# Histogram byte planes by wide two-source operations instead of narrow one-source operations

**Profiler page.** How to read it: one execution, slowest core, us unless ns; L and a number is a source line. 1 busy time by engine, 2 the same in 40 slices (tenths; PEclk the granted TensorE clock), 3 DMA queues, 4 the chain that set the end, 5 groups by cost and what they waited for, 6 DMA issues and landing times.

```text
span 866.5 us, 10594 instructions
## 1 busy us (share of the span) xinstructions
PE 586.0 (68%) x3796; PEld 372.0 (43%) x3796; DVE 505.1 (58%) x1434; ACT 249.2 (29%) x611; POOL 194.8 (22%) x228
## 2 busy tenths in 40 slices
PE   2677863830365696788667674255577469999996
PEld 2344543620244584677545463223446333333331
DVE  6987559810063774659354375686935655565654
ACT  3342202300031211022133321002354555455552
POOL 3000000677345312345436400200002500000000
PEclk8677575555565857678675565567579569999999
DMA  7000001100020000000011200300000000000000
GB/s 195 4 1 1 8 5 38 31 8 8 5 32 7 17 15 16 5 18 26 8 30 18 31 13 3 73 1 0 0 1 1 2 0 1 1 13 1 12 13 13
DMA packets 24956, 14.61 MB, mean 17 GB/s; under 512 B 13805, under 2 KB 22212, under 8 KB 24644
## 3 DMA queue, kind: packets, MB, share of 16 engines
q1 hardware_dynamic: 20292, 12.40, 5.6%
q0 software_dynamic: 4608, 1.48, 1.9%
HBM read 12.16 MB, written 1.71 MB: 16 GB/s over the span
## 4 chain that ended last, share of the span: by engine, by line
PE 53%; DVE 24%; issue 13%; ACT 5%; another core or an unknown queue 3%; DMA 1%; POOL 0%; SPq 0%; DVEq 0%; POOLq 0%
PE PS L1009 11%; PE PS L1183 7%; PE PS L1213 7%; DVE big L1640 4%; PE PS L1035 4%; PE PS L1192 2%; PE PS L904 2%; PE PS L895 2%; PE PS L877 2%; PE PS L1116 2%; PE PS L992 2%; DVE big L1684 2%; PE PS L867 2%; PE PS L856 2%
## 5 line engine op out<-in xcount | busy, mean ns | idle before, releaser
L539 POOL DMA_INDIRECT gs<-table_s_dram,idx x144 | 163.6, 1136 | 173.5 <-DVE val L1606 131.5
L1009 PE MATMUL PS<-big 128*128 128x128 fp8e4 x1024 | 101.1, 269 | 93.3 <-issue 80.8
L1009 PEld LDWEIGHTS PS<-big 128*128 128x128 fp8e4 x1024 | 86.3, 124 | 107.4 <-issue 93.4
L1640 DVE TENSOR_SCALAR big<-oute 128x256 int32<-128x256 int32 x256 | 59.5, 414 | 52.0 <-PE PS L1009 44.1
L1885 DVE TENSOR_TENSOR big<-big,PS 128x512 f32<-128x512 f32 x88 | 56.3, 683 | 49.2 <-PE PS L1192 49.2
L1183 PE MATMUL PS<-xq,keys 64*128 64x512 f32 x256 | 68.2, 650 | 6.0 <-ACT big L788 6.0
L1585 DVE TENSOR_TENSOR rsc<-PS,tmask 128x320 f32<-128x320 f32 (+4 forms) x18 | 8.0, 443 | 109.0 <-PE PS L980 82.8
L788 ACT ACTIVATE big<-PS,cols 128x512 f32<-128x512 f32 x88 | 53.4, 687 | 51.3 <-PE PS L1183 51.3
L1035 PE MATMUL PS<-w,xn 128*128 128x64 f32 x256 | 53.8, 379 | 0.0
L1035 PEld LDWEIGHTS PS<-w,xn 128*128 128x128 f32 x256 | 48.2, 281 | 5.9 <-issue 4.5
L992 PE MATMUL PS<-big,msg 128*120 128x276 bf16 (+49 forms) x218 | 41.8, 352 | 12.7 <-DVE big L1684 11.2
(11 more groups left out here) (317 smaller groups left out, 992.3 us busy)
## 6 DMA issues: line engine op xcount, KB each, us to landing
hiT<-rows_dram SPq DMA_DIRECT2D x12, 256.0 KB, 3.2
gs<-table_s_dram,idx POOLq DMA_INDIRECT x144
big<-in_L_ffn_edge_index_dram SPq DMA_DIRECT2D x1, 2048.0 KB, 11.1
big<-rows_dram SPq DMA_DIRECT2D x6, 256.0 KB
xq<-in_x_dram SPq DMA_DIRECT2D x2, 512.0 KB, 6.0
keys<-in_L_ffn_W_dram SPq DMA_DIRECT2D x2, 512.0 KB, 6.1
out_dram<-big SPq DMA_DIRECT2D x8, 128.0 KB, 2.4
dst_all<-in_L_ffn_W_dram SPq DMA_DIRECT2D x1, 512.0 KB, 7.6
```

Of the source, the lines that this page charges most:

```text
L539: nc.gpsimd.indirect_dma_start(gs[:, n % RB, j, :], None, table_s, bass.IndirectOffsetOnAxis(idx_s[:, c:c + 1], axis=0)).then_inc(sem(f"ro ...
L1009: ins = mm(count_acc, codes[:, 0, q, :], codes[:, 1, q, :], start=False, stop=False, skip_group_check=True)
L1640: V.tensor_scalar(planes[:, d, :, h, w], words[:, 2 * d + h, :], abs(6 - w), 0x40404040, ALU.logical_shift_left if w <= 6 else ALU.logical ...
```

**Starting point.**

- time, median of 3: 863.59 us (859.77 to 871.71)
- the profiled execution: time, span: 868.26 us, 866.5 us
- mean granted TensorE clock: 0.714
- PE (TensorE) busy: 586.0 us (68%)
- DVE (VectorE) busy: 505.1 us (58%)
- ACT (ScalarE) busy: 249.2 us (29%)
- POOL (GpSimd) busy: 194.8 us (22%)
- line 1009, histogram matmuls: 101.1 us busy, x1024; idle before them 93.3 us, of it 80.8 "issue"
- line 1640, planes: 59.5 us busy, x256; idle before them 52.0 us, of it 44.1 until TensorE's line 1009

**Reference program.**

```python
src = jnp.concatenate([edge_index[0], loops])
dst = jnp.concatenate([edge_index[1], loops])
e = leaky_relu(a_src[src] + a_dst[dst], negative_slope=0.2)
e_max = segment_max(e, dst, num_segments=M)
ee = exp(e - e_max[dst])
denom = segment_sum(ee, dst, num_segments=M)
alpha = ee / (denom[dst] + 1e-16)
msg = h[src] * alpha[:, :, None]
agg = segment_sum(msg, dst, num_segments=M) + b_gat
scores = layernorm(agg, ln_gamma, ln_beta).reshape(M, HEADS, NUM_EXPERTS).mean(1)
# top-2 experts of 4 by these scores; then attention and a second expert layer follow
```

**Modification.** The 32 plane operations of a chunk, each one source (256 words, shift by an immediate, AND with an immediate) become eight operations with two sources (1,024 words, shift by an immediate, AND with a tile of one column that is broadcast). The words of a chunk are laid out so that both digits and halves make one run, and the four shifts of ones become one operation of 1,024 words. The counts of semaphores follow.

```diff
         ones_i = sb("ones_i", [P, 1], I32)
+        mask_i = sb("mask_i", [P, 1], I32)
...
-        words = wide[:, NT * NE0 * C - 4 * HC:].bitcast(I32).rearrange("p (k n) -> p k n", k=4)
+        words = wide[:, NT * NE0 * C - 4 * HC:].bitcast(I32).rearrange("p (d n h) -> p d n h", d=2, h=2)
...
+            nc.gpsimd.memset(mask_i[:, :], 0x40404040).then_inc(sem("digit_rows"), 1)
...
-                pe.wait_ge(sem("planes_made"), 32 * (c + 1))
+                pe.wait_ge(sem("planes_made"), 8 * (c + 1))
...
-                    V.tensor_scalar(words[:, k, :], x, a, b, op0, *([op1] if op1 else [])).then_inc(sem("words_made"), 1)
-                dve.wait_ge(sem("words_made"), 8 * c + 4)
-                for k in range(4):
-                    V.tensor_tensor(words[:, k, :], ones_i[:, :].broadcast_to([P, HC]), words[:, k, :],
-                                    ALU.logical_shift_left).then_inc(sem("words_made"), 1)
-                dve.wait_ge(sem("words_made"), 8 * c + 8)
+                    V.tensor_scalar(words[:, k // 2, :, k % 2], x, a, b, op0, *([op1] if op1 else [])).then_inc(sem("words_made"), 1)
+                dve.wait_ge(sem("words_made"), 5 * c + 4)
+                flat = words[:, :, :, :].rearrange("p d n h -> p (d n h)")
+                V.tensor_tensor(flat, ones_i[:, :].broadcast_to([P, 4 * HC]), flat, ALU.logical_shift_left)\
+                    .then_inc(sem("words_made"), 1)
+                dve.wait_ge(sem("words_made"), 5 * c + 5)
                 if c >= 1:
                     dve.wait_ge(sem("planes_used"), c)
-                for d in range(2):
-                    for h in range(2):
-                        for w in range(8):
-                            V.tensor_scalar(planes[:, d, :, h, w], words[:, 2 * d + h, :], abs(6 - w), 0x40404040,
-                                            ALU.logical_shift_left if w <= 6 else ALU.logical_shift_right,
-                                            ALU.bitwise_and).then_inc(sem("planes_made"), 1)
+                every = mask_i[:, :].unsqueeze(1).broadcast_to([P, 2, 2 * HC])
+                for w in range(8):
+                    V.scalar_tensor_tensor(out=planes[:, :, :, :, w].rearrange("p d n h -> p d (n h)"),
+                                           in0=words[:, :, :, :].rearrange("p d n h -> p d (n h)"), scalar=abs(6 - w),
+                                           in1=every, op0=ALU.logical_shift_left if w <= 6 else ALU.logical_shift_right,
+                                           op1=ALU.bitwise_and).then_inc(sem("planes_made"), 1)
```

More of the change, by code:

```diff
@@ L478, in _ @@
                                     pattern=[[-1, P]], channel_multiplier=1).then_inc(sem("ident_made"), 1)
-            pool.wait_ge(sem("digit_rows"), 2)
+            pool.wait_ge(sem("digit_rows"), 3)
             at_digit = digit_row[:, :, :].rearrange("p a (h j w) -> p a h j w", h=2, j=4)
@@ L1056, in _ @@
             pe.wait_ge(sem("dparts_made"), 1)
-            pe.wait_ge(sem("digit_rows"), 3)
+            pe.wait_ge(sem("digit_rows"), 4)
             d_gather(0)
@@ L1661, in _ @@
                 row_hot(n)
-            dve.wait_ge(sem("digit_rows"), 3)
+            dve.wait_ge(sem("digit_rows"), 4)
             digit_planes(0)
```

**Predicted.** VectorE and TensorE take turns, so the planes' time lies on the path unless TensorE has other work. Planes +9 us on five chunks, shift of ones saving under 1 us: sum +8 us, 871 us, range 862 to 881.

**After the run.** Run time went up by 3.0%.

The kernel became slower: 888.64 us in the median of ten runs (885.95 to 891.66) against 864.37 us of before (856.33 to 871.71, ten runs). The ratio is 1.0305, with a 95% interval of 1.0273 to 1.0336. The profiled execution of after took 886.22 us, with a span of 884.4 us.

What follows compares the result with a forecast made beforehand.

Steps and rivals of the forecast that it cites:

- the price of the new operation: Plane operations on VectorE: 64 two-source operations of 1,024 words at 1.16 us each, 9.3 us a chunk, 1.9 us more.
- The overlap of some 60 ns: Plane operations on VectorE: each overlaps the next by some 60 ns, taking 1.22 us to an estimated 1.16 us.
- A start cost in each one-source operation: Old plane operations: 256 words in 232 ns, so faster per element than 1.04 ns, with a start cost in each.
- that the rest stays as it is: TensorE's histogram, line 1009: the +8 us sum has no term for a change in its length.
- the planes' growth, counted on five chunks: Planes, line 1640: on the path in some five chunks of eight, +9 us; slack of the other three swallows the rest.
- The strongest way to the other side: Histogram, line 1009: 216 fewer VectorE instructions shrink "issue" idle time (80.8 us) by a tenth or two; time near 856 us.
- VectorE and TensorE take turns at the planes: Planes of a chunk wait for TensorE's reads of the previous ones, TensorE for all planes; 4% of span, about 35 us.
- the slack of 4 us: Chunk at 308 us: planes end at 315.1 us while TensorE works on the expert layer until 319.15 us.
- The shift of ones: VectorE, mostly before the wait for TensorE: from 1.43 us to about 1.16 us, under 1 us saved on the path.
- The delay reached the end: After the histogram the chain goes on through the edge blocks; delay reaches the end, perhaps less a part swallowed by row waits.

**Why the prediction was wrong.**

The prediction said 871 us, with 862 to 881 us as the range and 0.16 for slower by over 2%; the kernel took 888.6 us, 3.05% more than before.

The planes are VectorE's operations at issue, in eight chunks. The histogram is TensorE's 128 matmuls a chunk that read them; a chunk's stretch is the time from the first of these matmuls to the last.

**The main cause.** The new plane operations have two sources and write only every eighth word, and together these doubled their time. They take 1.87 us each from start to start (119.7 / 64), 1.83 ns a word. The old operations, with one source, wrote the same strided words in 0.91 ns each (59.5 us for 65,536 words). The planes of a chunk went from 7.4 to 14.9 us, 60.2 us in all. With only the layout of the destination different, in runs of four adjacent words, the same two-source operation took 1,219 instead of 2,014 ns, the planes 73.4 us and the kernel 843.5 us. With only one source instead of two, still strided, the planes took 61.4 us and the kernel 859.2 us. With both differences the planes took 41.6 us and the kernel 813.0 us. So stride and second source each cost something alone, and both together twice what the old operations took.

Why the second source and the stride cost time, no trace shows.

**The step that failed: the price of the new operation.** The prediction took 1.04 ns a word from two-source operations on contiguous f32 tiles, and forecast 1.16 us each and 9.3 us a chunk. Both of those rows write adjacent words. The measured 14.9 us a chunk is 7.5 us more than before instead of 1.9 us. The forecast price was the right one for another layout: in runs of four it measured 9.2 us. The overlap of some 60 ns in it was an estimate; it was 144 ns with the stride (2,014 - 1,870) and 72 ns in runs of four (1,219 - 1,147). A start cost in each one-source operation did not show: from start to start they took 232 ns for 256 words and 959 ns for 1,024 (61.4 / 64). The rows of the old kernel held a hint that was not read: its strided plane operations of 256 words lasted 414 ns, and other one-source operations of 256 words, with a contiguous output, 287 ns.

```profile
L1629 DVE TENSOR_SCALAR oute<-dst_all 128x256 int32<-128x256 int32 x32 | 7.3, 287 | 0.0
```

It was no more than a hint, since from start to start the two are alike (59.5 / 256 = 232 ns and 7.3 / 32 = 228 ns).

**The step that failed with the other sign: that the rest stays as it is.** The prediction added the planes' growth, counted on five chunks, and took the histogram to be as long as before. In fact the stretches got shorter by 38 us (182.0 to 144.2 us for the same 1,024 matmuls), and this gave back more than half of the 60 us. The gaps in them come only with GpSimd's gathers: with the gathers replaced by fills of zeros, each stretch took 7.3 to 10.0 us in either kernel, and the change cost 54.5 us instead of 24 us. The strided one-source operations hold GpSimd (three gathers lasted 7.52, 7.88 and 7.06 us across the planes), so the gathers behind them came later, beside the histogram. The two-source operations let them go on during the planes, one every 1.8 to 1.9 us. Of the 144 gathers about 101 ran within the stretches before and 77 after; with one source and the stride kept it was 99, and the stretches added to 173 us. The three chunks in which a gather had been held gave back 27 of the 38 us. The other 11 us came from chunks in which none was held, and for them the reason is not shown; in the fourth, for example, the gathers began 4.6 us after the first matmul instead of 1.9 us.

Had the planes come out at the forecast 9.3 us, the time would have fallen to about 843 us, not risen to 871 us, as the kernel in runs of four shows with 9.2 us. The two errors had opposite signs and partly cancelled: that the miss was no more than 18 us is luck, since the second error alone would have made it 28 us.

Why the strided one-source operations held a gather is not shown. The 7.88 us of before lasted across all 32 operations of the chunk, not across one. Across the one-source operations in runs of four the gathers took 1.02 us, against mostly 0.94 us with no planes beside them, and followed one another every 1.3 us.

**The strongest way to the other side** was that the "issue" gaps shrink by a tenth or two because VectorE has 216 fewer instructions. The gaps did shrink, from 80.8 to 54.9 us, but mainly for another reason: with the same number of instructions and one source they were 76.2 us. The 25.9 us gained there are less than half of the 60.2 us that the planes lost.

**What was right.** VectorE and TensorE take turns at the planes, which are on the path. They grew so long that TensorE waited for them in eight chunks instead of five, and the slack of 4 us that the prediction had read in one chunk was gone. The shift of ones took 1.23 us a chunk (9.8 / 8) instead of 1.43 us, for a forecast of 1.16 us. The delay reached the end: planes and histogram together grew by 22.4 us (241.5 to 263.9) and the profiled span by 17.9 us.

What stays open is how a gather on GpSimd delays matmuls on TensorE. In the first chunk of before, single matmuls stand 2.8 us apart while gathers run one every 1.25 us:

```profile
200.56 0.26 PE L1009 MATMUL PS<-big 128*128 128x128 fp8e4 x1 [2.53 <-issue]
203.35 0.26 PE L1009 MATMUL PS<-big 128*128 128x128 fp8e4 x1 [2.54 <-issue]
```

```profile
201.13 0.94 POOL L539 DMA_INDIRECT gs<-table_s_dram,idx  x1 [0.30 <-issue]
202.37 0.94 POOL L539 DMA_INDIRECT gs<-table_s_dram,idx  x1 [0.30 <-issue]
```

Without gathers the histogram has none of these gaps. The traces do not show what the two share, and the gaps are not the histogram's alone: in the kernel with one source and runs of four, gathers that ran ahead of the first chunk's histogram stood beside gaps of 4.55 and 7.61 us at other matmuls.

**What to carry to other kernels.**

Price a VectorE operation by a row with the same number of sources and the same stride of the output. Where words can be permuted freely, try short runs of adjacent ones: with one source, operations of 1,024 words and runs of four, this kernel took 813 us against 861 us before. And when an engine's operations change form, look at who was held up by them: here no gather took more than 2.6 us, where three had taken over 7 us, and part of them moved out of TensorE's way (77 instead of 101 ran within the stretches).

**What the runs showed of the hardware that was not expected.**

- An int32 VectorE operation that writes every eighth word took 1.83 ns a word with two sources and 0.91 ns with one (0.94 ns in operations of 1,024 words); in runs of four adjacent words 1.12 and 0.63 ns (41.6 us / 65,536), starts of the operations included.
- A broadcast column as second source cost nothing that could be seen beside a full one: 1,219 ns with it, in runs of four, against 1.22 us for a contiguous f32 operation on two full operands.
- Short matmuls on TensorE come late while GpSimd issues indirect gathers: the 128 of the first chunk took 58 to 66 us beside some 40 gathers, and 9.2 to 9.6 us without any.
- A gather on GpSimd took 7.1 to 8.2 us across strided one-source int32 operations of VectorE, about 1.5 us across strided two-source ones, about 2.0 us across two-source ones in runs of four, and 1.02 us across one-source ones in runs of four; with no planes beside it, mostly 0.94 us.
